# Which partition holds which row: row 128t+p instead of row 4p+t of x on partition p of tile t

**Trace summary.** One profiled execution on the slowest core, in us unless ns is written; L12 is line 12 of the kernel. 1 busy time (PEld: TensorE's weight loads), 2 busy tenths in 40 slices (PEclk: granted clock), 3 DMA queues, 4 the chain that ended last, 5 costly groups with the idle time before them and its releaser, 6 DMA issues.

```text
span 238.5 us, 4183 instructions; the slowest of 8 cores (221.1 to 238.5 us)
## 1 busy us (share of the span) xinstructions
PE 167.9 (70%) x1404; PEld 107.9 (45%) x1404; DVE 143.1 (60%) x356; ACT 141.9 (60%) x251; POOL 88.2 (37%) x119
## 2 busy tenths in 40 slices
PE   1699990095971994699493934993684919959984
PEld 0332440042650672566273613662562608736773
DVE  2957760176952483689382815691665628948884
ACT  4847721086924794589483924894484917936751
POOL 1079994055220052277167020262222202622500
PEclk9979977559596598599889785798597967997995
DMA  7799986985998999989989797299989663973001
GB/s 152 137 316 331 209 80 103 259 125 143 277 94 118 250 125 246 98 253 151 255 122 238 139 209 153 84 129 239 147 210 172 179 143 143 171 201 161 3 0 44
DMA packets 10043, 39.39 MB, mean 165 GB/s; under 512 B 1384, under 2 KB 4392, under 8 KB 5928
## 3 DMA queue, kind: packets, MB, share of 16 engines
q1 hardware_dynamic: 7864, 25.24, 52.3%
q10 hardware_dynamic: 2160, 13.91, 27.0%
HBM read 22.07 MB, written 17.07 MB: 164 GB/s over the span
## 4 chain that ended last, share of the span: by engine, by line
DMA 45%; PE 23%; issue 15%; ACT 8%; DVE 7%; ACTq 0%; DVEq 0%
DMA scratch<-bdw 23%; DMA bdr<-scratch 21%; PE bank L500 5%; PE bank L528 5%; PE bank L543 5%; PE bank L484 3%; ACT PTh L366 2%; DVE PTl L748 2%; PE bank L511 1%; ACT bdw L355 1%; DMA acc<-x 1%; ACT bdr L361 1%; DVE hb L786 1%; ACT hb L372 1%; PE bank L451 1%
## 5 line engine op out<-in xcount | busy, mean ns | idle before, releaser
L736 DVE CUSTOM_DVE_ANT_0 bdr<-bank,bdr 128x512 f32<-128x512 f32 x64 | 43.9, 686 | 72.4 <-issue 41.4
L361 ACT ACTIVATE bdr<-bdr,nmax 128x512 f32<-128x512 f32 x64 | 46.3, 724 | 65.1 <-DVE nmax L736 54.9
L484 PE MATMUL bank<-slot_k,slot_qu 32*128 32x512 f16 x64 | 28.7, 448 | 51.5 <-DVE nmax L736 51.5
L748 DVE TENSOR_TENSOR PTl<-bank,PTh 128x512 f16<-128x512 f32 x64 | 43.7, 683 | 6.7 <-ACT PTh L366 6.7
L289 POOL TENSOR_SCALAR hh<-hb 128x512 f16<-128x512 f32 (+1 forms) x24 | 14.8, 616 | 88.3 <-DVE hb L786 87.6
L528 PE MATMUL bank<-xnT,w 128*128 128x512 f16 (+1 forms) x144 | 47.0, 443 | 0.2 <-DVE hb L786 0.2
L500 PE MATMUL bank<-tab,bdr 128*128 128x128 f32 x256 | 44.9, 306 | 1.2 <-DVE PTl L748 0.8
L366 ACT ACTIVATE PTh<-bank 128x512 f16<-128x512 f32 x64 | 37.8, 590 | 7.4 <-PE bank L500 7.2
L500 PEld LDWEIGHTS bank<-tab,bdr 128*128 128x128 f32 x256 | 35.4, 161 | 13.5 <-issue 6.7
L355 ACT ACTIVATE bdw<-bank 128x512 f32<-128x512 f32 x58 | 34.4, 600 | 4.7 <-DMA scratch<-bdw 2.6
L471 PE MATMUL bank<-slot_p,slot_qv 32*128 32x512 f16 x64 | 27.1, 446 | 6.3 <-ACT bdw L355 6.3
(11 more groups left out here) (106 smaller groups left out, 206.9 us busy)
## 6 DMA issues: line engine op xcount, KB each, us to landing
scratch<-bdw SPq DMA_DIRECT2D x16, 1026.0 KB, 16.3
bdr<-scratch ACTq DMA_DIRECT2D x13, 1024.0 KB, 13.0
bdr<-scratch SPq DMA_DIRECT2D x3, 1024.0 KB, 9.7
wstage<-W SPq DMA_DIRECT2D x8, 344.0 KB
w2stage<-W SPq DMA_DIRECT2D x8, 128.0 KB
w2stage<-W SPq DMA_DIRECT2D x8, 44.0 KB
tab<-table SPq DMA_DIRECT2D x1, 320.0 KB, 4.1
wpj<-wproj ACTq DMA_DIRECT2D x1, 260.0 KB, 3.5
```

The source lines that it names most:

```text
L361: act.activation(e, e, ACT.Exp, bias=nmax[:, i:i + 1], scale=-1.0).then_inc(s["exp_done"], 1)
L484: pe.matmul(ac_ps[:, :], slot["qu"][r, n, t * P:(t + 1) * P], slot["k"][r, n, :], start=True, stop=True).then_inc(s["ac_mm"], 1)
L736: V.tensor_tensor_reduce(out=bdr[:, r, t, :], in0=ac_ps[:, :], in1=bdr[:, r, t, :], scale=-SCALE, scalar=3.0e38, op0=ALU.add, op1=ALU.min, ...
L748: V.tensor_tensor(PTl[:, k % PTR, :], turned_bank(k)[:, :], PTh[:, k % PTR, :], ALU.subtract).then_inc(s["lo_made"], 1)
```

**Old kernel.**

| | before |
|---|---|
| device time, median of 3 runs | 256.9 us (256.46 to 257.36) |
| span of the profiled execution, slowest core (its own device time was not recorded) | 238.5 us |
| spans of the eight cores | 221.1 to 238.5 us |
| busy on that core: PE, DVE, ACT, POOL | 167.9, 143.1, 141.9, 88.2 us |
| DMA: packets, bytes, mean rate | 10,043, 39.39 MB, 165 GB/s |
| device memory read, written | 22.07 MB, 17.07 MB |

**Reference program.**

```python
# per core: x is (512, 128) float32; 16 heads of 8; 8 experts with F = 344, top 2
xn0 = layernorm(x)
# attention on xn0, with relative positions
xn = layernorm(xn0) * gamma + beta
q, k, val = xn @ Wq + bq, xn @ Wk + bk, xn @ Wv + bv        # 16 heads of 8
p  = sinusoidal_encodings(512, 128) @ Wpos
AC = einsum("ihd,jhd->hij", q + u, k)
BD = relative_shift(einsum("ihd,jhd->hij", q + v, p))
attn_out = einsum("hij,jhd->ihd", softmax((AC + BD) / sqrt(128)), val) @ Wf + bf
# experts on xn0: two of eight for each row, weights cw from a softmax of xn0 @ Wr
ffn_out = sum_e cw[:, e] * ((silu(xn0 @ W1[e]) * (xn0 @ W3[e])) @ W2[e])
out = x + attn_out + ffn_out

def _relative_shift(emb):          # (l1, l2) -> a column of zeros in front, then read with another row length
    padded = concatenate([zeros((l1, 1)), emb], axis=-1)
    return padded.reshape(l2 + 1, l1)[1:, :].reshape(l1, l2)
```

**Change tried.** Row 128t+p of x lies on partition p of tile t in all stages. The load of x, the store of the result and the transfers to and from `scratch` then have one packet for each row and not one for each partition: 2,052 B instead of 8,208 B for the writes, 2,048 B instead of 8,192 B for the reads, 512 B instead of 2,048 B for x and the result. The number of transfers, the bytes and the waits between them stay. The strided copy into `x2T` and the strided operand of the q projection become plain.

```diff
--- before.py
+++ after.py
@@ -206,15 +206,14 @@
         def read_scores(eng, h):
             ge(eng, s_written[h % WRING], 16 * (h // WRING + 1))
             ge(eng, "turned_mm", T * (h - RING + 1))
-            eng.dma_start(bdr[:, h % RING, :, :].rearrange("p t s -> p (t s)"),
-                          scratch[h, S:S * (S + 1)].rearrange("(p w) -> p w", p=P)).then_inc(s_read[h % RING], 16)
+            eng.dma_start(bdr[:, h % RING, :, :],
+                          scratch[h, S:S * (S + 1)].rearrange("(t p w) -> p t w", t=T, p=P)).then_inc(s_read[h % RING], 16)
 
         BIASED = ("qv", "k", "qu")
 
         @block.sync
         def _(sp):
-            sp.dma_start(acc[:, :, :].rearrange("p t d -> p (t d)"),
-                         x.rearrange("(p t) d -> p (t d)", t=T)).then_inc(s["x_in"], 16)
+            sp.dma_start(acc[:, :, :], x.rearrange("(t p) d -> p t d", t=T)).then_inc(s["x_in"], 16)
             sp.dma_start(tab[:, :], table).then_inc(s["tab_in"], 16)
             sp.dma_start(msk[:, :], masks).then_inc(s["cols_in"], 16)
             sp.dma_start(rows[:, :], rowsd.partition_broadcast(P)).then_inc(s["rows_in"], 16)
@@ -231,8 +230,8 @@
                 ge(sp, "bd_odd_out", min(T * (h + 1), PRE) // 2)
                 if h == 0:
                     sp.wait_ge(s["pad_set"], 1)
-                sp.dma_start(scratch[h].rearrange("(p w) -> p w", p=P),
-                             bdw[:, h % WRING, :, :].rearrange("p t s -> p (t s)")).then_inc(s_written[h % WRING], 16)
+                sp.dma_start(scratch[h].rearrange("(t p w) -> p t w", t=T, p=P),
+                             bdw[:, h % WRING, :, :]).then_inc(s_written[h % WRING], 16)
 
             write_scores(0)
             write_scores(1)
@@ -244,8 +243,7 @@
                 write_scores(h)
 
             sp.wait_ge(s["heads_added"], 1)
-            sp.dma_start(out.rearrange("(p t) d -> p (t d)", t=T),
-                         acc[:, :, :].rearrange("p t d -> p (t d)")).then_inc(s_out, 16)
+            sp.dma_start(out.rearrange("(t p) d -> p t d", t=T), acc[:, :, :]).then_inc(s_out, 16)
             sp.wait_ge(s_out, 16)
 
         @block.gpsimd
@@ -392,9 +390,7 @@
             act.activation(warm[:, 1:2], eps_c[:, :], ACT.Exp)
             hold_high(1, "p")
             act.wait_ge(s["x2T_mm"], 1)
-            act.activation(x2T[:, :].rearrange("p (q t) -> p q t", t=T),
-                           x2T_ps[:, :].rearrange("p (t q) -> p q t", t=T),
-                           ACT.Identity, bias=beta_c, scale=gamma_c).then_inc(s["x2T_made"], 1)
+            act.activation(x2T[:, :], x2T_ps[:, :], ACT.Identity, bias=beta_c, scale=gamma_c).then_inc(s["x2T_made"], 1)
             act.wait_ge(s["x1T_mm"], 1)
             act.activation(xnT[:, 0, :], x1T_ps[:, :], ACT.Copy).then_inc(s["x_hi"], 1)
             act.wait_ge(s["bias_made"], 3)
@@ -448,8 +444,7 @@
                 pe.matmul(p_ps[n][:, :], wp4[:, n * P:(n + 1) * P], pe_sb, start=True, stop=True).then_inc(s["p_mm"], 1)
 
             def project_q(n):
-                pe.matmul(q_ps[n][:, :].rearrange("p (t q) -> p t q", t=T), wq4[:, n * P:(n + 1) * P],
-                          x2T[:, :].rearrange("p (q t) -> p t q", t=T), start=True, stop=True).then_inc(s["q_mm"], 1)
+                pe.matmul(q_ps[n][:, :], wq4[:, n * P:(n + 1) * P], x2T[:, :], start=True, stop=True).then_inc(s["q_mm"], 1)
 
             def project_k(n):
                 pe.matmul(k_ps[n][:, :], wk4[:, n * P:(n + 1) * P], x2T[:, :], start=True, stop=True).then_inc(s["k_mm"], 1)
```

**Outcome.** Change in run time: +13.9%.

| | before | after |
|---|---|---|
| device time, median of 4 runs each | 256.93 us (256.46 to 257.36) | 293.14 us (291.59 to 295.65) |
| ratio, 95% interval | | 1.1385 (1.1337 to 1.1432) |
| profiled execution: own time, span | not recorded, 238.5 us | 293.56 us, 291.2 us |
| DMA packets, bytes | 10,043, 39.39 MB | 23,100, 39.41 MB |

The change made the kernel 36 us slower.

A forecast was written before the change was run, and what follows sets the result against it. The prediction took the DMA engines to bind the kernel where the change acts: about 5 us more on DMA legs, perhaps 0.5 us for x and the result, about 0.5 us back from strides, sum +5 us: 261.5 us, between 251 and 274 us.

The forecast's parts named there:

- What bounds the kernel: Chain that ended last: DMA engines bind; 45% of 238.5 us, 107 us, is DMA, nearly all scores to scratch and back.
- The price of a packet: Scratch transfers, 512 packets instead of 128: 57 ns a packet from weight loads, estimated overhead 5 to 15 ns each.
- The writes' "some more": Writes to scratch: unsized extra for 2,052 B rows starting at every multiple of 4 B, within the 4 to 6% a transfer.
- The rival, at 248 us: Scratch transfers: if shorter packets interleave better, 8% off the DMA legs makes 248 us; faster was given 0.27.
- The strided operands: q projection and x2T activation, ahead of the first write: strides go, giving back about 0.5 us once.
- The 512 B packets of x: Loading x and storing the result in 512 B packets: may add 0.5 us.

The follow-up runs named there:

- rows apart: Changed kernel, relative shift left out, rows of 2,116 B written 2,560 B apart: 181.88 us from the start of their place, 212.39 us 4 B further on.

**Why the prediction was wrong.**

**The main cause.** The 36 us come from the writes to scratch, whose rows of 2,052 B start at every multiple of 4 B, so that only 1 start in 16 falls on a multiple of 64 B. With the writes alone cut into such rows the kernel before went from 262.3 to 350.6 us. With the rows put at multiples of 2,048 B the changed kernel took 180.2 us and the kernel before, its rows aligned too, 175.0 us: what else the change brings, the packet count of reads and writes, their order, the 512 B packets of x and the result, is worth at most 5 us together when no start is out of line. Those two kernels leave the relative shift out.

**What bounds the kernel: right.** The prediction said that the DMA legs of the chain of waits, scores to scratch and back, set the time. They grew from 107 us to 186 us, while PE's part of the chain fell from 55 us (23%) to 38 us (13%).

**The price of a packet: right for what it was read from, and misapplied.** The prediction took 57 ns a packet, all included, from the loads of weights, and put the overhead at 5 to 15 ns, 0.1 to 0.4 us a transfer. For reads it holds: with the reads alone cut, the kernel took 265.5 against 262.3 us, within the spread of the runs. The overhead was even well sized: the middle read packet of 2,048 B took 84 ns and that of 8,192 B 309 ns, so three packets more cost 27 ns, 9 ns each. The packets that the price was read from load data, and all of them start at multiples of 64 B, since the weights' rows are of 512 B and 2,752 B. They say nothing of a write that starts out of line. The Trainium skill, in "DMA: Bandwidth & Descriptors", section "Specifications", has 512 B as the least size for the full rate; with rows in line this case agrees, as 2 KB packets cost at most 5 us of 175 us against 8 KB packets.

**The writes' "some more": the step that failed.** The prediction saw that the writes' rows would now start at every multiple of 4 B and gave this, with the overhead, 4 to 6% of a transfer, 5 us in all (which would make 261.9 us; it wrote 261.5). The overhead alone was 0.1 to 0.4 us of that transfer, so about 0.5 us, an estimate from its own figures, was left for the starts, and no row of the trace gave it. The median write went from 16.3 to 21.0 us, 29%, and the median read beside it from 13.0 to 16.9 us, 30%, though its addresses stay at multiples of 2,048 B: 4.7 and 3.9 us in place of some 0.7. The DMA legs of the chain grew by 79 us in place of 5, between two profiled spans that are 53 us apart, where the device times are 36 us apart; the other parts of the chain shrank. The price isn't paid by each packet: half of the changed kernel's 2,052 B packets took 85 ns or less for 2 KB, while a tenth took over 607 ns; in rows of 2,112 and 2,116 B with starts in line the tenth began at 149 and 159 ns.

**The rival, at 248 us: refuted.** It read 74 ns a KB for scratch packets of 8 KB against 52 for the weights as a sign that shorter packets would interleave better. The 74 ns were the sign of starts out of line already in the kernel before, whose 8,208 B packets start at multiples of 16 B: with them aligned it went from 262.3 to 175.0 us, the 8 KB reads landed in 8.5 us in place of 13.0, and the second queue, which holds most of the reads, paid 51 ns a KB (25.8% of 16 x 173.0 us over 13.91 MB), about the weights' 52, in packets as long as before. The 0.60 us a packet given for the 74 ns is that of an 8 KB packet; 27.0% of 16 x 238.5 us over 2,160 packets is 0.48 us, as 496 of them are shorter. The clue was in the profile of the kernel before: loads of weights at 303 GB/s and scratch traffic at 166 to 211 GB/s with engines equally busy. The prediction blamed the packets' length where it was the address.

**The strided operands: mis-sized, and without weight.** The prediction took 2.10 us for q against 1.76 us for k, and 0.78 us for the activation, as a sign of 0.5 us to win once. The activation took 0.78 us with and without stride. The q and k times stem from a granted clock of 0.51 and 0.57, where the stride hardly showed; at 1.00 in the same trace a pair of strided q matmuls took 2.04 us and k's 1.04 us, and the plain q pair 1.13 us in the changed kernel, so 0.9 us a pair came back. The chain reached the activation 2 us later all the same, and three of the four pairs end after the first write has been issued.

**The 512 B packets of x.** The prediction gave 0.5 us to x and the result. On the eight cores the load of x took 3.3 to 4.9 us to land before and 3.9 to 7.5 us after; on the slowest core of each it was 3.3 and 4.0 us.

**How far the mechanism goes.** The start is what counts. A row whose end alone is out of line took 181.9 us, its start moved by 4 B 212.4 us. That neighbours share 64 B at their seam (199.9 us against 242.9 us of the kernel before, 0.82, where rows apart had 0.81) and that rows lie 2,048 B apart (0.83) don't matter. What makes the changed kernel's rows worse still, 1.14 times the kernel before where all rows 4 B past stand at 0.81 to 0.83, stays open: its starts take all sixteen offsets within 64 B, and no run tried another single offset or two offsets mixed. The length by itself is an unlikely cause, as the rows apart were, like rows of 2,052 B, 4 B longer than a multiple of 64 B. Open too is why the cut writes cost less in the changed kernel's order (1.14) than in the order of before (1.33); with rows in line the order gave nothing. Why a start out of line is slow isn't shown either. The page's bytes read, 22.07 MB in every run, don't speak against a re-reading of partly filled blocks in the memory: the bytes written beside them follow the rows' lengths (17.04 MB for 2,048 B, 17.60 MB for 2,116 B), so the page gives what the transfers ask for.

The Trainium skill's "DMA: Bandwidth & Descriptors", section "How a descriptor splits into AXI transactions", says that a descriptor that doesn't start at a multiple of 256 B has its first transaction start at the 256 B boundary below. Counted by it, an estimate from that page, a row of 2,116 B takes nine transactions in line and 4 B past alike, and a row of 2,052 B nine from any of its starts against eight for a row of 2,048 B in line, an eighth more. The measurements differ: 4 B past cost 30 us with the rows apart, a write of the changed kernel landed in 21.0 us against 7.2 us with its rows in line, and rows that start at multiples of 64 B only took 177.7 us, no more than those at multiples of 512 B (181.9 us).

**What to carry to other kernels.**

Before a transfer to device memory is cut, joined or moved, write down where each of its packets starts, and compare GB/s at equal DMA share with a stretch whose packets start in line: a lower rate at full share asks for the address first, and for the packet length last. A price read from loads is not a price of stores. Where the layout of a scratch area is free, let each packet written start at a multiple of 64 B: here starts in line were worth 87 us of 262 us in the kernel before, 2,112 B rows at multiples of 64 B took 177.7 us beside 242.9 us of the kernel before, and the packet length from 8 KB down to 2 KB cost at most 5 us. All these kernels leave the relative shift out, which needs rows of 513 numbers read with rows of 512; no run had both the shift and starts in line.

**What the runs showed of the hardware that was not expected.**

- Writes of 8,208 B packets at multiples of 16 B landed in 16.3 us for 1 MB, with eight cores at it; 8,192 B packets at multiples of 2,048 B, 8,192 B from one another, landed in 6.0 us.
- Reads at aligned addresses suffer from such writes beside them: 13.0 us to land against 8.5 us, and 24.6 us with the writes alone cut to 2,052 B.
- A matmul whose 512 moving columns are read with a stride of four took 1.08 us against 0.59 us plain at a granted clock of 1.00, and about the same as a plain one at the lower clock (1.08 against 1.03 to 1.06 us).
- The time of a kernel with starts out of line differed with the chip, that of the ones in line showed no such spread: the kernel before took 262.3, 261.4 and 242.9 us on three chips, the kernels whose starts were in line 175.0 to 181.9 us on the same three, though none of them ran on two.
- Shifting every start by the same 4 B cost 22 to 30 us (177.7 to 199.9 us, 181.9 to 212.4 us), far less than the mixed offsets of 2,052 B rows (293.1 us for the changed kernel against 180.2 us in line).
